# A graph layer with residual and LayerNorm: adjacency blocks transposed in place in a ring of five 4 MB units

**Profile.** The page is one execution under the profiler, slowest core; times in us unless marked ns, Lnnn a source line. Parts: engine busy times, 40 slices in busy tenths (PEclk is TensorE's granted clock), DMA queues, the critical chain, the costliest instruction groups (busy, mean ns, idle before and its releaser), DMA issues.

```text
span 779.6 us, 7328 instructions
## 1 busy us (share of the span) xinstructions
PE 570.3 (73%) x2368; PEld 205.3 (26%) x2368; DVE 608.6 (78%) x435; ACT 23.1 (3%) x57; POOL 48.8 (6%) x90
## 2 busy tenths in 40 slices
PE   2957677868768786876887677687768778777755
PEld 2712222313213231321323122232222223222221
DVE  1657787887888788888888888887888888788665
ACT  1400000000000000000000000000000000000000
POOL 0000010010101001010000101001010100101002
PEclk9989989979898998989979988998997889998968
DMA  9999999999999999999999999999999999999990
GB/s 308 319 301 350 360 361 363 369 370 368 372 369 370 370 370 371 369 371 370 369 372 368 370 368 369 368 367 369 367 369 369 369 371 368 369 366 334 285 282 26
DMA packets 159406, 272.88 MB, mean 350 GB/s; under 512 B 9152, under 2 KB 33856, under 8 KB 159264
## 3 DMA queue, kind: packets, MB, share of 16 engines
q1 hardware_dynamic: 79360, 136.46, 51.9%
q10 hardware_dynamic: 79312, 134.27, 50.9%
q0 software_dynamic: 720, 1.97, 0.7%
HBM read 270.57 MB, written 2.10 MB: 350 GB/s over the span
## 4 chain that ended last, share of the span: by engine, by line
DMA 69%; DVE 14%; issue 8%; ACTq 6%; PE 2%; ACT 1%; DVEq 0%; POOLq 0%; POOL 0%
DMA raw<-in_adj_dram 69%; DVE trn L369 11%; ACTq L152 3%; DVE trn L354 2%; ACTq L159 2%; PE h_ps L248 1%; PE acc L236 1%; PE rows_ps L273 0%; PE acc L261 0%; ACT x_t L198 0%; DVEq L364 0%; ACT sum_t L212 0%; DVE sum_t L323 0%; ACT L198 0%; ACTq L191 0%
## 5 line engine op out<-in xcount | busy, mean ns | idle before, releaser
L369 DVE STREAM_TRANSPOSE trn<-raw 128x2048 f32<-128x2048 f32 x244 | 549.6, 2290 | 146.3 <-DMA raw<-in_adj_dram 146.3
L261 PE MATMUL acc<-trn,h 128*64 128x512 f32 x2048 | 519.4, 665 | 176.7 <-DVE trn L369 171.4
L261 PEld LDWEIGHTS acc<-trn,h 128*64 128x64 f32 x2048 | 157.0, 152 | 527.3 <-issue 306.9
L413 POOL TENSOR_TENSOR var_eps<-moments,eps 128x4 f32<-128x4 f32 x16 | 3.1, 191 | 715.0 <-DVE moments L339 715.0
L273 PE MATMUL rows_ps<-fold,sum_t 128*128 128x64 f32 x128 | 33.3, 406 | 12.0 <-DVE sum_t L323 12.0
L273 PEld LDWEIGHTS rows_ps<-fold,sum_t 128*128 128x128 f32 x128 | 31.1, 327 | 25.2 <-DVE sum_t L323 13.8
L212 ACT ACTIVATE sum_t<-acc,bias_col 128x512 f32<-128x512 f32 x16 | 11.0, 688 | 725.8 <-PE acc L261 349.2
L354 DVE STREAM_TRANSPOSE trn<-raw 128x2048 f32<-128x2048 f32 (+1 forms) x13 | 27.1, 2123 | 3.2 <-DMA raw<-in_adj_dram 3.2
L323 DVE TENSOR_TENSOR sum_t<-sum_t,x_t 64x256 f32<-64x256 f32 x32 | 12.8, 401 | 14.4 <-ACT sum_t L212 14.2
L236 PE MATMUL acc<-ident,trn 128*64 128x128 f32 x128 | 11.0, 344 | 13.9 <-DMA trn<-in_x_dram 9.4
L415 POOL TENSOR_TENSOR rstd<-var_eps,minus_half 128x4 f32<-128x4 f32 x16 | 16.6, 1040 | 1.3
(11 more groups left out here) (16 smaller groups left out, 4.2 us busy)
## 6 DMA issues: line engine op xcount, KB each, us to landing
raw<-in_adj_dram SPq DMA_DIRECT2D x244, 512.0 KB, 13.4
raw<-in_adj_dram ACTq DMA_DIRECT2D x244, 512.0 KB, 14.0
raw<-in_adj_dram SPq DMA_DIRECT2D x22, 256.0 KB, 10.5
raw<-in_adj_dram ACTq DMA_DIRECT2D x22, 256.0 KB, 10.7
trn<-in_x_dram SPq DMA_DIRECT2D x1, 2048.0 KB, 8.4
out_dram<-normed POOLq DMA_DIRECT2D x15, 128.0 KB, 5.6
raw<-in_adj_dram SPq DMA_DIRECT2D x4, 128.0 KB, 8.6
raw<-in_adj_dram ACTq DMA_DIRECT2D x4, 128.0 KB, 8.0
```

Source lines behind the costliest of these rows:

```text
L261: last = nc.tensor.matmul(acc[parity][e * F:(e + 1) * F, :], h[:, chunk, :], trn[:, k % TRN, c, :, :].rearrange("p s q -> p (s q)"), start ...
L369: nc.vector.transpose(trn[:, k % TRN, c:c + HC, g * US:(g + 1) * US, :], raw[:, u % RAW, :].rearrange("p (s c r) -> p c s r", s=US, r=SQ)[ ...
```

**Timings so far.**

| | before |
|---|---|
| time, median of 3 runs | 781.68 us |
| the profiled execution's span | 779.6 us |
| TensorE matmuls busy | 570.3 us (73%) |
| DVE busy | 608.6 us (78%) |
| ACT busy | 23.1 us (3%) |
| GpSimd busy | 48.8 us (6%) |
| moved by DMA | 272.88 MB, mean 350 GB/s |
| share of loads of `adj` in the chain that ended last | 69% |

**Task.**

```python
# x (8192, 64), adj (8192, 8192), W (64, 64), b (64,), all float32
h = x @ W
y = x + (adj @ h + b)
m = jnp.mean(y, axis=-1, keepdims=True)
v = jnp.var(y, axis=-1, keepdims=True)
out = (y - m) / jnp.sqrt(v + 1e-5)
```

**Change tried.** The ring now has five units of 4 MB, each a whole piece of 16 rows by 512 columns a partition, loaded with four DMAs of 1 MB. DVE transposes each 32x32 block where it lies, with four instructions a unit (four chunks each), and `trn` is gone; TensorE reads a chunk from the ring as 16 runs of 32 columns. A unit is loaded again when its matmuls are done. The first five units are issued by SyncE alone, later ones by SyncE and ACT. The last unit comes in four lots of 4 rows a partition, each multiplied on its own with 128 columns a matmul. TensorE adds x into the accumulator with two matmuls a block, in place of DVE. All loops are unrolled.

```diff
-        raw = sb("raw", [P, RAW, US * WIDTH])
-        trn = sb("trn", [P, TRN, CPP, SUB, SQ])
+        ring = sb("ring", [P, RING, SUB, WIDTH])
...
+        def load_unit(eng, n, quadrants):
+            b, k = divmod(n, UPB)
+            if n >= RING:
+                eng.wait_ge(unit_used, n - RING + 1)
+            elif n == RING - 1:
+                eng.wait_ge(x_transposed, GROUPS)
+            if n < END:
+                for a in quadrants:
+                    eng.dma_start(ring[a * SQ:(a + 1) * SQ, n % RING, :, :],
+                                  adj_v[b, a, k]).then_inc(unit_landed[n % RING], 16)
+            else:
+                for lot in range(GPU):
+                    at = slice(lot * SPL, (lot + 1) * SPL)
+                    for a in quadrants:
+                        eng.dma_start(ring[a * SQ:(a + 1) * SQ, n % RING, at, :],
+                                      adj_v[b, a, k][:, at]).then_inc(lot_landed[lot], 16)
...
+            for n in range(UNITS):
+                load_unit(sp, n, (0, 2, 1, 3) if n < RING else (0, 1))
...
+            for n in range(RING, UNITS):
+                load_unit(act, n, (2, 3))
+                if (n - RING + 1) % UPB == 0:
+                    evacuate((n - RING + 1) // UPB - 1)
+            evacuate(LAST - 1)
+            evacuate(LAST)
...
+            def multiply(b, k, c, subs):
+                chunk, e = k * CPU + c, c % 2
+                return nc.tensor.matmul(
+                    acc[b % 2][e * F:(e + 1) * F, subs.start * SQ:subs.stop * SQ], h[:, chunk, :],
+                    ring[:, (b * UPB + k) % RING, subs, c * SQ:(c + 1) * SQ],
+                    start=(chunk < 2), stop=(chunk >= CHUNKS - 2 and subs.stop == SUB))
+            def add_x(b):
+                v = (b % BPQ) * VPB
+                for e in range(2):
+                    at = acc[b % 2][e * F:(e + 1) * F, :].rearrange("k (v e r) -> k e v r", e=2, r=SQ)[:, e]
+                    nc.tensor.matmul(at, ident[:, e * F:(e + 1) * F], x_t[:, v:v + VPB, b // BPQ, :],
+                                     start=False, stop=False)
...
+                for g in range(GPU):
+                    pe.wait_ge(group_turned, n * GPU + g + 1)
+                    if n < END:
+                        for c in range(g * CPG, (g + 1) * CPG):
+                            last = multiply(b, k, c, slice(0, SUB))
+                    else:
+                        for c in range(CPU):
+                            last = multiply(b, k, c, slice(g * SPL, (g + 1) * SPL))
+                    if k == 0 and g == 0:
+                        add_x(b)
+                last.then_inc(unit_used, 1)
...
+                for g in range(GPU):
+                    if n < END:
+                        at = ring[:, n % RING, :, g * CPG * SQ:(g + 1) * CPG * SQ]
+                    else:
+                        dve.wait_ge(lot_landed[g], 16 * NQ)
+                        at = ring[:, n % RING, g * SPL:(g + 1) * SPL, :]
+                    blocks = at.rearrange("p s (c r) -> p s c r", r=SQ)
+                    nc.vector.transpose(blocks, blocks).then_inc(group_turned, 1)
```

More of the change, by code:

```diff
@@ L18, in gnn_residual_layernorm @@
     ACT = mybir.ActivationFunctionType
-    ENG = mybir.EngineType
     P = 128
@@ L31, in gnn_residual_layernorm @@
     WIDTH = 512
[L32 to L43, removed]
+    UPB = QUAD // WIDTH
+    CPU = WIDTH // SQ
+    UNITS = BLOCKS * UPB
+    RING = 5
+    GPU = 4
+    CPG = CPU // GPU
+    SPL = SUB // GPU
     XP = N // P
-    XB = ROWS // XP
     BPQ = BLOCKS // NQ
+    VPB = ROWS // (2 * SQ)
     GROUP = 4
@@ L49, in gnn_residual_layernorm @@
     EPS = 1e-5
-    assert UNITS % RAW == 0 and PIECES % TRN == 0 and XP == 2 * SQ and CHUNKS == XP
+    LAST = BLOCKS - 1
+    END = UNITS - 1
+    assert XP == 2 * SQ and CHUNKS == XP and SUB * WIDTH >= XP * F
     ctx = ExitStack()
@@ L61, in sem @@
             return ctx.enter_context(nc.semaphore(name))
-        raw = sb("raw", [P, RAW, US * WIDTH])
-        trn = sb("trn", [P, TRN, CPP, SUB, SQ])
+        ring = sb("ring", [P, RING, SUB, WIDTH])
         h = sb("h", [P, CHUNKS, F])
-        x_sb = trn[:, TRN - 1, HC:CPP, :, :].rearrange("p c s q -> p (c s q)").rearrange(
-            "p (m k) -> p m k", k=F)
+        x_sb = ring[:, RING - 1, :, :].rearrange("p s w -> p (s w)")[:, 0:XP * F].rearrange("p (m k) -> p m k", k=F)
         x_t = sb("x_t", [P, SQ, NQ, SQ])
@@ L95, in gnn_residual_layernorm @@
         bias_landed = sem("bias_landed")
-        unit_landed = [sem(f"unit_landed{i}") for i in range(RAW)]
-        lot_landed = {k: [sem(f"lot_landed{k}_{i}") for i in range(len(LOTS[k]))] for k in LOTS}
+        unit_landed = [sem(f"unit_landed{i}") for i in range(RING)]
+        lot_landed = [sem(f"lot_landed{i}") for i in range(GPU)]
+        group_turned = sem("group_turned")
+        unit_used = sem("unit_used")
         consts_zeroed = sem("consts_zeroed")
@@ L103, in gnn_residual_layernorm @@
         h_ready = sem("h_ready")
-        half_ready = sem("half_ready")
-        half_used = sem("half_used")
         sum_left = sem("sum_left")
-        sum_ready = sem("sum_ready")
         rows_ready = sem("rows_ready")
@@ L116, in gnn_residual_layernorm @@
         stored = [sem(f"stored{i}") for i in range(2)]
-        adj_v = adj.rearrange("(b g s q) (a k w) -> b a k g q s w", g=2, s=US, q=SQ, a=NQ, k=PIECES)
-        adj_parts = adj.rearrange("(b s q) (a j w) -> b a j q s w", s=SUB, q=SQ, a=NQ, w=PC * SQ)
+        adj_v = adj.rearrange("(b s q) (a k w) -> b a k q s w", s=SUB, q=SQ, a=NQ, k=UPB)
         out_v = out.rearrange("(b p t) k -> b p t k", b=BLOCKS, t=TILES)
-        x_t_blocks = x_t[:, :, :, :].rearrange("k (b v) a r -> k b a v r", b=BPQ)
@@ L122, in gnn_residual_layernorm @@
-        LAST = BLOCKS - 1
         block = ctx.enter_context(nc.Block())
[L126 to L138, removed]
@@ L143, in load_unit @@
[L143 to L161, removed]
@@ L192, in _ @@
             act.dma_start(bias_col[0:F, :], bias.rearrange("(f a) -> f a", a=1)).then_inc(bias_landed, 16)
-            for u in range(RAW):
-                load_unit(act, 0, u, (2, 3))
             for g in range(GROUPS):
@@ L206, in _, with evacuate @@
             act.wait_ge(bias_landed, 16)
-            def evacuate(b, parity):
-                act.wait_ge(half_used, (b + 1) * PIECES * 2)
-                nc.scalar.activation(sum_t[:, parity, :], acc[parity][:, :], ACT.Identity,
+            def evacuate(b):
+                act.wait_ge(unit_used, (b + 1) * UPB)
+                nc.scalar.activation(sum_t[:, b % 2, :], acc[b % 2][:, :], ACT.Identity,
                                      bias=bias_col[:, 0:1]).then_inc(sum_left, 1)
[L215 to L223, removed]
+            for n in range(RING, UNITS):
[4 more added lines that the diff above has]
+            evacuate(LAST)
         @block.tensor
@@ L253, in _, with to_rows @@
             pe.wait_ge(h_ready, GROUPS)
[L255 to L269, removed]
+            def multiply(b, k, c, subs):
[10 more added lines that the diff above has]
+                                     start=False, stop=False)
+            def to_rows(b):
+                pe.wait_ge(sum_left, b + 1)
+                if b > 0:
                     pe.wait_ge(y_ready, b)
@@ L273, in to_rows @@
                     last = nc.tensor.matmul(rows_ps[:, t, :],
-                                            sum_t[:, parity, :].rearrange("m (p t) -> m t p", t=TILES)[:, t, :],
+                                            sum_t[:, b % 2, :].rearrange("m (p t) -> m t p", t=TILES)[:, t, :],
                                             fold[:, :], start=True, stop=True)
                 last.then_inc(rows_ready, 1)
-            def body(b, parity, peeled):
-                first = peeled and parity == 0
-                if not peeled:
+            for n in range(UNITS):
+                b, k = divmod(n, UPB)
+                if k == 0 and b >= 2:
                     pe.wait_ge(sum_left, b - 1)
[L283 to L291, removed]
-                    else:
[L293 to L301, removed]
+                for g in range(GPU):
[3 more added lines that the diff above has]
+                            last = multiply(b, k, c, slice(0, SUB))
+                    else:
+                        for c in range(CPU):
[3 more added lines that the diff above has]
+                last.then_inc(unit_used, 1)
+                if k == 1 and b > 0:
+                    to_rows(b - 1)
+            to_rows(LAST)
         def centre(eng, b):
@@ L305, in centre, with scale @@
                               ALU.subtract).then_inc(centred_ready, 1)
-        def scale(eng, b, parity):
+        def scale(eng, b):
             eng.wait_ge(centred_ready, b + 1)
             eng.wait_ge(rstd_ready, b + 1)
-            eng.tensor_tensor(normed[:, parity, :, :], centred[:, :, :],
+            eng.tensor_tensor(normed[:, b % 2, :, :], centred[:, :, :],
```

(75 more changed lines are left out.)

**Forecast.** The prediction took the kernel to be bound by its loads over most of the run, and summed 781.7 - 10 (last block) - 2 (tail) - 3 (start) = 766.7, rounded to 767 us; range 753 to 784, 8 times in 10.

**After the run.** The edit cost 4.1% of the run time.

The changed kernel takes 817.49 us, the median of 4 runs (812.01 to 821.58), where the kernel before takes 783.36 us beside it: a ratio of 1.041, with an interval of 1.031 to 1.051. It is slower, and above the range that was given. The profiled execution took 814.59 us, its span is 812.5 us.

What follows compares the result with a forecast made beforehand.

Steps and rivals of the forecast that it cites:

- the start: Loads from 0 to 60 us: full rate would give 9 us; counted as 3 us gain, with one queue issuing.
- The rate of the middle: Loads from 300 to 500 us, 370 GB/s: no gain, as bytes and 2 KB runs stay and engines are full.
- The last block: Its 12.6 MB loaded in runs of 512 columns, not 128: 34 us in place of 44.5, about 10 us less.
- The tail: After the last byte, one transpose instead of three and no DVE addition of x: some 2 us less.
- The way to the other side: In-place transposes or strided matmuls exceed a unit's 11.3 us load; 3.0 us a transpose gives about 820 us; slower 0.15.

**Why the prediction was wrong.**

The prediction was 767 us, with a range from 753 to 784; the kernel took 817.49 us against 783.36, slower by 4%.

**The main cause.** The change lets SyncE alone issue the first five units of 4 MB, in 1 MB loads that each fill one quadrant of 32 partitions. Loads that fill only one half of the partitions, 0 to 63 or 64 to 127, moved 205 to 220 GB/s in all here, against 355 to 392 when both halves were filled evenly, in 2 KB runs. Giving the first units to both queues again, SyncE for the lower and ACT for the upper half, with all else of the change kept, took 764.48 us where the changed kernel took 823.97 on the same chip. That it is the half and not the queue is shown from both sides: two queues that filled the same half moved 207 GB/s, and one queue whose loads spanned all 128 partitions moved 392 GB/s, at the same load size, with the same 2 KB runs and with as many rows read by a load. The Trainium skill says the same under SBUF — State Buffer, section "Door 1: The DMA port swizzle": partitions 0 to 31 and 0 to 63 reach the same 8 of 16 ports, for which it gives some 218 GB/s. The 205 to 220 GB/s agree. The same page's section "Can I just issue two DMAs to hit both halves?" says that two loads on opposite halves gain only 6% over one; here two queues on opposite halves moved 375 to 377 GB/s from 10 to 40 us, two on the same half 207 and one queue that filled one quadrant at a time 215, so for a stream of 1 MB loads the measurement decides against it.

**The step that failed: the start.** The prediction read the 312 GB/s from 20 to 40 us of the kernel before as one rate with room above it, noted that one queue would issue instead of two, and counted 3 us of gain; it had no term for a loss from that one queue. The rate was a mean of two. The DMA view of the kernel before, cut finer, shows it: a line gives a queue's packets, MB and the time of its packets, q1 for SyncE and q10 for ACT. From 22 to 32 us both queues move 367 GB/s in sum:

```profile
q10 hardware_dynamic: 944, 1.84, 52.4%
q1 hardware_dynamic: 948, 1.81, 52.4%
```

From 33 to 39 us SyncE's is alone, since ACT had been copying x and `h` and issued no load from 15.4 to 33.5 us, and the rate is 212 GB/s:

```profile
q1 hardware_dynamic: 655, 1.25, 105.8%
q10 hardware_dynamic: 11, 0.02, 1.4%
```

From 54 to 60 us it is ACT's queue that has the most, 1.10 of 1.32 MB, and the rate is 220. The busy share of the DMA engines, 1.05 and 1.07, hardly tells the two rates apart. How much the start costs can be read from stretches, where the last number of a line is GB/s, first of the kernel before, besides its 312 from 20 to 40 us:

```profile
0.00:20.00 20.00, 6.12 (x56) 5.74 (x58) 3.44 (x2) 3.15 (x12) 1.49 (x13) 0.93 0.93 308
40.00:60.00 20.00, 10.99 (x46) 3.44 (x44) 10.07 (x5) 0.00 (x0) 0.00 (x0) 0.78 1.06 302
60.00:80.00 20.00, 13.41 (x58) 3.93 (x54) 14.40 (x7) 0.00 (x0) 0.00 (x0) 0.96 1.06 359
80.00:100.00 20.00, 15.66 (x64) 4.82 (x64) 16.77 (x10) 0.69 (x1) 0.00 (x0) 0.91 1.05 360
```

and of the changed kernel:

```profile
0.00:40.00 40.00, 24.83 (x222) 18.85 (x224) 8.89 (x4) 12.17 (x41) 1.48 (x13) 0.91 1.01 228
40.00:160.00 120.00, 51.04 (x196) 16.10 (x194) 50.20 (x28) 0.69 (x1) 0.00 (x0) 0.73 1.07 247
```

By 160 us the kernel before had moved 54.9 MB (these rates, then 368 GB/s from 100 us) and the changed one 38.8 MB. The 16.1 MB that are missing take 42 us at 379 GB/s: a loss of 42 us stands where the prediction had a gain of 3. The slow stretch is longer than the first five units, since SyncE's queue stays behind. From 100 to 160 us it still carried far more than ACT's:

```profile
q1 hardware_dynamic: 4934, 9.81, 70.3%
q10 hardware_dynamic: 2826, 5.62, 36.0%
```

At the end it was alone again, with 3.63 MB from 770 to 790 us at 183 GB/s. What this backlog costs over the whole run was not isolated; a kernel that gave ACT alone the next five units, to pay it off, put both queues on one half and took 851.0 us.

**The rate of the middle.** The prediction expected no gain there, since bytes and runs stay. The loads went at 379 GB/s in place of 369 from 300 to 700 us. Over 160 to 700 us, 10 GB/s more are 5.4 MB, or 14 us. The argument that failed is that engines which count as always busy are full: they had a better rate. The larger loads are the likely reason: with 512 KB in place of 1 MB loads, all else as in the kernel with both queues, the time rose from 764.48 to 782.95 us, and the rate at 20 to 30 us fell from 378 to 355 GB/s. For the middle itself it is not shown, since other kernels with 1 MB loads reached only 368 to 376 GB/s there.

**The last block.** The prediction gave 10 us to longer runs, 512 columns in place of 128. With the short runs put back on two of the three units, in the kernel with both queues, the time was 10 to 15 us longer (779.0 us, the median of its four shortest runs, against 764.48 and 768.54 in two sets), at 270 GB/s where they are loaded. By that rate they cost 8.6 us (an estimate), and the rest of the difference goes with a slower middle. The term is real and of the size said.

**The tail.** Some 2 us less were expected behind the last byte, one transpose in place of three. The chain's end in the changed kernel has five transposes in a row, 10.98 us, where before had three with 4.46 us: DVE takes up a 4 MB unit only when all of it is there, began the last whole one at 782.79 us and was busy from then to 801.79 us. No gain there. In all the end is about 4 us longer, 33 against 29 us beyond the loading: from 740 us to the end of the span 72 us for 14.8 MB, of which 39 us are loading at 379 GB/s, against 80 us for 18.7 MB from 700 us before, 51 us of it at 369. The kernel with both queues, which has the same five transposes, needs 24 us by the same reckoning (from 720 us to its end at 761.6, with 6.6 MB at 373 GB/s). So the 33 us are, as estimates, the 29 of before less some 10 for the longer runs, plus some 5 for the tail and some 9 for SyncE's lone queue, which took back what the last block had gained. The three parts, start, middle and end, make 42 - 14 + 4 = 32 us, and the profiled spans differ by 812.5 - 779.6 = 33 us.

**The way to the other side.** As a way to a slower kernel the prediction named slower in-place transposes or matmuls, at about 820 us. The time is close to that, but for another reason: a transpose took 2282 ns (2290 before) and a matmul 645 ns (668 before) in the middle. The right time on that side came from the wrong mechanism.

**What to carry to other kernels.**

Ask of every stretch of loads which partitions are being filled at that moment, not only how many queues or bytes are in flight: loads that each lie in partitions 0 to 63 or 64 to 127 need a partner on the other half beside them, on another queue (375 to 377 GB/s here), or should span all partitions (389). To alternate halves on one queue helped less: 312 GB/s with 128 KB pieces, and a kernel that still took 809.54 us. Who issues the first few loads can decide more than the first few microseconds, since here a queue that started behind stayed behind until the end. A mean rate below the best one, with engines counted as busy, is a reason to cut the stretch finer and by queue before a number is put on it.

**What the runs showed of the hardware that was not expected.**

- From 10 to 40 us, with both queues on opposite halves, loads of 1 MB moved 375 to 377 GB/s in four profiles and loads of 512 KB 355 in one, both with 2 KB runs; in the middle, from 300 to 700 us, the two meet (368 to 379 and 363 to 369). One queue with 1 MB loads over all 128 partitions moved 389 GB/s from 10 to 35 us.
- One queue moved 215, 237 and 312 GB/s when it changed half every 1 MB, 256 KB and 128 KB, as if neighbouring loads overlapped at their edges.
- Two queues that both went round the quadrants moved 218 GB/s from 50 to 160 us, with both at work: the rate of one half. They had fallen into step, on the same half in 107 of the 110 us, by each queue's packets counted in the order of its loads.
- An in-place transpose of 32x32 blocks, and matmuls that read 32-column pieces 2 KB apart, cost what the separate buffer and contiguous reads cost: 2282 against 2290 ns a transpose, and 1.94 us for eight matmuls at a granted clock of 1.00 in both.
